# A selective scan in which TensorE makes part of the input products that GpSimd made alone

### What does this kernel compute?

```python
def _selective_scan(u, delta, A, Bm, Cm):
    ...
    def step(h, inp):
        ut, dt, bt, ct = inp
        dA = jnp.exp(dt[..., None] * A)
        h = dA * h + (dt * ut)[..., None] * bt[:, :, None, :]
        y = jnp.sum(h * ct[:, :, None, :], axis=-1)
        return (h, y)
    _, ys = jax.lax.scan(step, h0, (uT, dT, BT, CT))
...
xs = jnp.concatenate([x_hwwh, jnp.flip(x_hwwh, axis=-1)], axis=1)
x_dbl = jnp.einsum('bkdl,cd->bkcl', xs, x_proj_weight)
dts = jnp.einsum('bkrl,kdr->bkdl', x_dbl[:, :, :R], dt_projs_weight)
delta = jax.nn.softplus(dts + dt_projs_bias[None, :, :, None])
out_y = _selective_scan(xs, delta, A, Bs, Cs)
```

### What does the change do?

In units with k = 2 and n of at least 1 (15 of 64), TensorE makes g. A table of 128 x 1,024 for each state and image, eight diagonal blocks that hold B, lies in DRAM: it is zeroed in the stage before, its diagonals are filled in the first two tiles, and a table is loaded for each state of each tile. Once a tile, TensorE transposes delta x of direction 2 and ScalarE copies it to SBUF. Eight matmuls of 128 x 128 then write g of the unit into dA[0], and ScalarE's exp goes into the ring of g instead; VectorE's recurrence reads both with their roles exchanged. GpSimd leaves these units out. Some preparation steps of TensorE stand at other units, and two constants are now bf16.

```diff
-    STEPS_AT = (3, 7, 11, 15)
+    STEPS_AT = (2, 6, 10, 14)
...
-    ADD_AT = (18, 26, 34, 42)
+    TERMS_AT = {18: (0, 1), 20: (2,), 21: (3,), 22: (4,)}
+    TERMS_PERIOD = 8
...
+    MADE = 2
+    TURN_AT = 3
...
+    def made(i):
+        return i % NK == MADE and i >= NK
...
-        pick = a.sb("pick", [P, P])
-        ones = a.sb("ones", [P, HF])
+        pick = a.sb("pick", [P, P], BF16)
+        ones = a.sb("ones", [P, HF], BF16)
...
+            def fill_diagonal(b, n):
+
+                there = tables[b * (NS - 1) + n - 1].rearrange("p (m c) -> (p m c)", m=BLOCKS)
+                there = bass.AP(there.tensor, there.offset, [[L + 1, P], [P, BLOCKS]])
+                sp.dma_start(there, xdbl_dram[RK + n, b, :].rearrange("(m p) -> p m", p=P),
+                             allow_slow_non_contiguous=True).then_inc(diagonals, 16)
+
+            def load_table(t, n):
+                b = place(t)[0]
+                sp.dma_start(table[:, n % 2], tables[b * (NS - 1) + n - 1]).then_inc(table_loaded[n % 2], 16)
...
+            def make_g(n):
+                for m in range(BLOCKS):
+                    mm = pe.matmul(dA[0][:, m * P:(m + 1) * P], dtu_t[:, m * P:(m + 1) * P],
+                                   table[:, n % 2, m * P:(m + 1) * P], start=True, stop=True, skip_group_check=True)
+                return mm
...
                     for i in range(U):
                         n, k = i // NK, i % NK
+                        if k == 0 and n:
+
+                            pe.wait_ge(scanned, t * U + (i + 1 + RING))
+                            pe.wait_ge(table_loaded[n % 2], t * (16 * (NS // 2 - 1 + n % 2)) + 16 * ((n + 1) // 2))
+                            make_g(n).then_inc(g_made, 1)
                         if k == 0:
 
                             pe.wait_ge(c_done, t * NS + (n + 1))
+                        if i == 0:
+                            pe.wait_ge(dtu_ready, t * NK + (MADE + 1))
+                            flipped(states, dtu[:, MADE], True, True).then_inc(dtu_flipped, 1)
+                            pe.wait_ge(dtu_turned, t + 1)
...
-                        act.wait_ge(scanned, t * U + (i - 1 + RING))
+                        if made(i):
+
+                            act.wait_ge(h_used, t * U + (i + 1 + USED - RING))
+                        else:
+                            act.wait_ge(scanned, t * U + (i - 1 + RING))
...
-                        act.activation(dA[i % 2][:], delta[:, s, k], ACT.Exp,
+                        act.activation(g[:, i % RING] if made(i) else dA[i % 2][:], delta[:, s, k], ACT.Exp,
                                        scale=a_par[:, s, k * NS + n:k * NS + n + 1]).then_inc(exp_ready, 1)
+                        if i == TURN_AT:
+                            act.wait_ge(dtu_flipped, t + 1)
+
+                            act.wait_ge(g_made, t * MADE_UNITS + 1)
+                            act.activation(dtu_t[:], states[:], ACT.Identity).then_inc(dtu_turned, 1)
...
+            def recur(i, k, t):
+                v.wait_ge(exp_ready, t * U + (i + 1))
+                if made(i):
+                    v.wait_ge(g_made, t * MADE_UNITS + (i // NK + 1))
+                    x, y = g[:, i % RING, L - 1::-1], dA[i % 2][:, L - 1::-1]
+                    v.tensor_tensor_scan(x, x, y, 0.0, ALU.mult, ALU.add).then_inc(scanned, 1)
+                    return
```

More of the change, by code:

```diff
@@ L160, in _, with scan_inputs @@
             mm.then_inc(spread, 1)
-def scan_inputs(nc, sems, xn, w_in, w_xproj, taps, xc_dram, z_dram, xdbl_dram):
+def scan_inputs(nc, sems, xn, w_in, w_xproj, taps, xc_dram, z_dram, xdbl_dram, tables):
+    BLANK = 512
+    BLANKS = NB * (NS - 1) * L // JT // BLANK
+    blanks = tables.rearrange("n p c -> (n p c)").rearrange("(j p r c) -> j p r c", j=JT, p=P, c=BLANK)
     with ExitStack() as ctx:
@@ L176, in scan_inputs @@
         zero = a.sb("zero", [P, HF], BF16)
+        blank = a.sb("blank", [P, BLANK])
         ps = [a.ps(f"ps{i}", [P, L]) for i in range(2)]
@@ L181, in scan_inputs @@
         x_stored = [sems(f"pin_x_stored{i}") for i in range(NB)]
-        projected, evacuated, tapped, conv_done, xc_ready, tile_done, zeroed, xd_ready, xd_stored = (
-            sems(f"pin_{n}") for n in ("projected", "evacuated", "tapped", "conv_done", "xc_ready",
-                                       "tile_done", "zeroed", "xd_ready", "xd_stored"))
+        projected, evacuated, tapped, conv_done, xc_ready, tile_done, zeroed, xd_ready, xd_stored, blanked, wiped = (
+            sems(f"pin_{n}") for n in ("projected", "evacuated", "tapped", "conv_done", "xc_ready", "tile_done", "zeroed",
+                                       "xd_ready", "xd_stored", "blanked", "wiped"))
         block = ctx.enter_context(nc.Block())
@@ L208, in _ @@
             load(1, 1)
+            sp.wait_ge(blanked, 1)
             with sp.Fori(0, JT // 2 - 1) as pair:
@@ L215, in _ @@
                     load(jj + s + 2, s)
+                    sp.dma_start(blanks[jj + s], blank[:].unsqueeze(1).to_broadcast([P, BLANKS, BLANK])) \
+                        .then_inc(wiped, 16)
             for j in range(JT - 2, JT):
                 store(j)
+                sp.dma_start(blanks[j], blank[:].unsqueeze(1).to_broadcast([P, BLANKS, BLANK])).then_inc(wiped, 16)
             for b in range(NB):
@@ L223, in _ @@
             sp.wait_ge(xd_stored, 16)
+            sp.wait_ge(wiped, 16 * JT)
         @block.tensor
@@ L294, in _ @@
             v.memset(zero[:], 0.0).then_inc(zeroed, 1)
+            v.memset(blank[:], 0.0).then_inc(blanked, 1)
             v.memset(pad[:].rearrange("p b h w -> p (b h w)"), 0.0).then_inc(conv_done, NB)
@@ L314, in _, with scan @@
                                                        tapped if t < 8 else conv_done, 1)
-def scan(nc, sems, ident_in, w_dt, params, xc_dram, xdbl_dram, y_dram):
+def scan(nc, sems, ident_in, w_dt, params, xc_dram, xdbl_dram, tables, y_dram):
     U = NK * NS
@@ L348, in scan, with pooled, slot_freed @@
     DIAG_AT = 40
+    MADE = 2
+    TURN_AT = 3
     USED = RING + 1
     ADDED = NS
+    def made(i):
+        return i % NK == MADE and i >= NK
+    MADE_UNITS = sum(made(i) for i in range(U))
+    POOL_UNITS = U - MADE_UNITS
+    def pooled(i):
+        return sum(not made(m) for m in range(i + 1))
+    def slot_freed(n):
+        return n - PR if n >= PR else n - (NS - PR) if n < NS - PR else n - NS
     def turned(ap):
@@ L385, in scan @@
         prod = a.sb("prod", [P, PR, L])
-        yt = a.sb("yt", [P, L])
+        table = a.sb("table", [P, 2, L])
+        dtu_t = a.sb("dtu_t", [P, L])
+        yt = t_u[:, NK - 1]
         dA = [a.ps(f"dA{i}", [P, L]) for i in range(2)]
@@ L392, in scan @@
         b_loaded = [sems(f"scan_b_loaded{i}") for i in range(2)]
+        table_loaded = [sems(f"scan_table_loaded{i}") for i in range(2)]
         (wiped, cleared, const_loaded, steps_loaded, c_loaded, c_turned, c_ready, dts_ready, raw, decayed, plus_one, logged,
          summed, delta_ready, dtu_ready, exp_ready, g_ready, scanned, turned_back, h_used, c_done, p_done, d_ready, skipped,
-         a_made, y_evac, y_stored) = (
+         a_made, y_evac, y_stored, diagonals, dtu_flipped, dtu_turned, g_made) = (
              sems(f"scan_{n}") for n in ("wiped", "cleared", "const_loaded", "steps_loaded", "c_loaded", "c_turned", "c_ready",
@@ L398, in scan @@
                                          "dtu_ready", "exp_ready", "g_ready", "scanned", "turned_back", "h_used",
-                                         "c_done", "p_done", "d_ready", "skipped", "a_made", "y_evac", "y_stored"))
+                                         "c_done", "p_done", "d_ready", "skipped", "a_made", "y_evac", "y_stored",
+                                         "diagonals", "dtu_flipped", "dtu_turned", "g_made"))
         block = ctx.enter_context(nc.Block())
@@ L437, in _ @@
             load_b(1)
+            for n in range(1, 4):
+                fill_diagonal(0, n)
             load_channels(1)
@@ L442, in _ @@
                 for n in range(NS):
-                    sp.wait_ge(g_ready, U * t + NK * n + NK + 1)
+                    sp.wait_ge(g_ready, POOL_UNITS * t + pooled(NK * n + NK - 1) + 1)
                     if t * NS + n + 2 < TILES * NS:
                         load_b(t * NS + n + 2)
-                    if n == 3:
+                    if n + 1 < NS:
+                        if n == 0:
+                            sp.wait_ge(g_made, t * MADE_UNITS + 1)
+                        elif t or n > 1:
+                            sp.wait_ge(g_made, t * MADE_UNITS + n)
+                        if t == 0:
+                            sp.wait_ge(diagonals, 16 * min(n + 3, NS - 1))
+                        elif t == JT and n == 0:
+                            sp.wait_ge(diagonals, 16 * NB * (NS - 1))
+                        load_table(t, n + 1)
+                    if t == 0 and n + 4 < NS:
+                        fill_diagonal(0, n + 4)
+                    if t == 1 and n:
```

(67 more changed lines are left out.)

### What did one profiled run look like?

One profiled execution on the slowest core, in us unless ns is written; L12 is line 12 of the kernel. 1 busy time (PEld: TensorE's weight loads), 2 busy tenths in 40 slices (PEclk: granted clock), 3 DMA queues, 4 the chain that ended last, 5 costly groups with the idle time before them and its releaser, 6 DMA issues. The chain is left out here.

```text
span 7974.6 us, 82976 instructions
## 1 busy us (share of the span) xinstructions
PE 6539.4 (82%) x27725; PEld 3974.6 (50%) x27762; DVE 5707.2 (72%) x4670; ACT 4472.4 (56%) x4663; POOL 4241.2 (53%) x1818
## 2 busy tenths in 40 slices
PE   8997777777777777777777777989778889799998
PEld 3434565555555555555655554434344434345554
DVE  5545999999999999999999996421399479303551
ACT  1116777777777777777777773201388345103550
POOL 0005999999989999998999993100000058100000
PEclk9998998889999898998989898999899989899999
DMA  2121111111111111111111113101311100122112
GB/s 85 61 74 42 56 59 56 58 59 59 57 56 59 56 57 60 60 56 56 61 53 61 58 56 135 63 21 42 42 32 30 44 4 0 41 71 67 46 41 75
DMA packets 192738, 432.98 MB, mean 54 GB/s; under 512 B 70635, under 2 KB 75243, under 8 KB 192188
## 3 DMA queue, kind: packets, MB, share of 16 engines
q1 hardware_dynamic: 192396, 428.64, 16.6%
HBM read 341.15 MB, written 87.43 MB: 54 GB/s over the span
## 5 line engine op out<-in xcount | busy, mean ns | idle before, releaser
L700 POOL TENSOR_TENSOR scan_g<-scan_b_row,scan_dtu 128x1024 f32<-128x1024 f32 x1536 | 3590.8, 2379 | 338.6 <-PE scan_states L475 325.3
L711 DVE TENSOR_TENSOR_SCAN scan_dA<-scan_dA,scan_g 128x1024 f32<-128x1024 f32 x768 | 1758.3, 2289 | 206.4 <-ACT scan_dA L636 203.6
L636 ACT ACTIVATE scan_dA<-scan_delta,scan_a_par 128x1024 f32<-128x1024 f32 x1536 | 1702.8, 1117 | 310.4 <-DVE scan_g L711 286.3
L711 DVE TENSOR_TENSOR_SCAN scan_g<-scan_dA,scan_g 128x1024 f32<-128x1024 f32 x768 | 1743.4, 2270 | 96.7 <-ACT scan_dA L636 96.7
L475 PE MATMUL scan_states<-scan_ident,scan_g 128*128 128x128 f32 x6144 | 974.2, 310 | 816.9 <-DVE scan_prod L717 805.8
L475 PEld LDWEIGHTS scan_states<-scan_ident,scan_g 128*128 128x128 f32 x6144 | 823.6, 162 | 1084.3 <-issue 1057.6
L475 PE MATMUL scan_states<-scan_ident,scan_back 128*128 128x128 f32 x6144 | 947.8, 305 | 168.4 <-ACT scan_back L597 164.8
L597 ACT ACTIVATE scan_back<-scan_dA 128x1024 f32<-128x1024 f32 x769 | 786.4, 1023 | 517.3 <-DVE scan_dA L711 514.7
L475 PEld LDWEIGHTS scan_states<-scan_ident,scan_back 128*128 128x128 f32 x6144 | 810.8, 158 | 407.4 <-ACT scan_back L597 298.8
L690 POOL TENSOR_TENSOR scan_dtu<-scan_delta,scan_xc 128x1024 f32<-128x1024 f32 x96 | 252.5, 2630 | 675.3 <-ACT scan_delta L594 670.6
L1500 DVE TENSOR_REDUCE att_top<-att_ps_s 128x1 f32<-128x1024 f32 x320 | 390.7, 1221 | 245.7 <-PE att_ps_s L1401 212.0
(11 more groups left out here) (196 smaller groups left out, 8469.3 us busy)
## 6 DMA issues: line engine op xcount, KB each, us to landing
scan_b_row<-xdbl_dram SPq DMA_DIRECT2D x384, 512.0 KB, 3.6
scan_xc<-xc_dram SPq DMA_DIRECT2D x25, 512.0 KB, 3.2
y_dram<-scan_yt SPq DMA_DIRECT2D x25, 512.0 KB, 5.5
z_dram<-pin_zt SPq DMA_DIRECT2D x24, 512.0 KB, 2.7
xc_dram<-pin_xc SPq DMA_DIRECT2D x24, 512.0 KB, 4.0
out_y<-y_dram SPq DMA_DIRECT2D x4, 3072.0 KB, 11.1
out_z<-z_dram SPq DMA_DIRECT2D x4, 3072.0 KB, 12.4
proj_o<-o SPq DMA_DIRECT2D x8, 1536.0 KB, 6.6
```

Source lines behind the costliest of these rows:

```text
L636: act.activation(dA[i % 2][:], delta[:, s, k], ACT.Exp, scale=a_par[:, s, k * NS + n:k * NS + n + 1]).then_inc(exp_ready, 1)
L700: pool.tensor_tensor(turned(unit) if k % 2 else plain(unit), plain(b_row[:, n % 2]), plain(dtu[:, k]), ALU.mult).then_inc(g_ready, 1)
L711: v.tensor_tensor_scan(x if k % 2 else y, x, y, 0.0, ALU.mult, ALU.add).then_inc(scanned, 1)
```

### How fast was the old version?

| | before |
|---|---|
| time, median of 3 runs | 7974.01 us (7971.97 to 7977.81) |
| profiled execution, its time | 7976.43 us |
| profiled execution, its span | 7974.6 us |
| mean granted TensorE clock | 0.925 |
| TensorE (PE) busy | 6539.4 us, 82% |
| VectorE (DVE) busy | 5707.2 us, 72% |
| ScalarE (ACT) busy | 4472.4 us, 56% |
| GpSimd (POOL) busy | 4241.2 us, 53% |

### What did the forecast say?

VectorE was taken to bound the scan, with 165 us of work in a tile of about 176.5 us. The terms 1.9 + 2 + 0.8 - 1.5 gave 3.2 us a tile, 77 us over 24 tiles: 8050 us, range 7920 to 8170.

### Did it help?

Change in run time: +0.48%.

The changed kernel takes 8012.43 us (8011.17 to 8021.65, 5 runs) against 7977.81 us (7971.97 to 7979.62, 5 runs) of the kernel before beside it: ratio 1.0048, 95% interval [1.0033, 1.0062], 34.6 us slower. Its profiled span is 8010.2 us, before 7974.6.

What follows compares the result with a forecast made beforehand.

Steps and rivals of the forecast that it cites:

- The tile's start: At a tile's start TensorE is held until ScalarE has copied the transposed delta x: 0.8 us a tile lost.
- One more make of g behind the products at the tile's end: Beside products going back at a tile's end, where VectorE already waits 1.86 us for TensorE: 1.9 us a tile lost.
- four groups of terms: Bursts of TensorE's work in a tile; g's makes behind them were to cost 0.5 us each, 2 us a tile.
- Earlier steps: TensorE's steps placed earlier should remove waits like VectorE's 0.82 us plus some shorter ones: 1.5 us a tile saved.
- What the change removes lies beside the path: In the scan, the 15 GpSimd products of 2.38 us a tile that are removed do not set the time.
- A busier TensorE runs at a better clock: In the scan, TensorE's added work raises its clock; part of the way to 7900 us, without its own size.
- a faster end: TensorE's work fits its gaps, better clock, 3 us a tile off VectorE's idle time: 7900 us; chance of faster 0.28.
- The sum of 3.2 a tile: Net loss forecast in the scan: 1.9 + 2 + 0.8 - 1.5 = 3.2 us a tile, 77 us over 24 tiles.

### Why was the prediction right, and where its terms were not?

The forecast was slower, 8050 us within 7920 to 8170; 8012.43 us was measured, 34.6 us slower where the sum gave 77. The direction and the bound were right: VectorE sets the pace, its recurrences kept their 2.27 to 2.30 us, and taking products from GpSimd did not shorten its waits for ScalarE. The direction is in part luck: it comes from the one term that the forecast put far too low.

**The main cause** is the once-a-tile transposing of delta x, which TensorE needs in order to make g, with TensorE held until ScalarE has copied the result. With it, VectorE takes 13.86 us from a tile's unit 2 to its unit 6 instead of 10.47, 81 us over 24 tiles. With the transposing and the copy left out alone, that stretch took 10.72 us and the kernel 7943.83 us, where the changed kernel takes 8012.43 and the kernel before, beside that run, 7984.2. The makes of g, which were the visible new work, are not the cause: with those left out alone the stretch still took 13.75 us and the kernel 8037.11 us, though TensorE's clock fell in that run as well.

The terms of the forecast, in us a tile:
- The tile's start was put at 0.8, for TensorE held until ScalarE has copied delta x. The stretch grew by 3.4, of which leaving the transposing out gives back 3.1. The mechanism was right and the size wrong by a factor of four: the hold is the whole round, 3.24 us in the tile shown, with 1.97 us for the transposing itself, 1.02 us for the copy and the hand-overs between, and all of it reaches VectorE, since ScalarE's evacuation of y and the exp that VectorE needs stand behind it in order. TensorE has just stood 3.67 us there and transposes at a granted clock of 0.50, the lower level (eight blocks take 1.04 to 1.09 us at the higher). The kernel before shows the same pause and the same 1.97 us at that place, so this could have been read ahead. With the last product of the tile before moved ahead of the transposing, the kernel still took 7988.36 us, so some two thirds of what leaving it out gives back stayed lost.
- One more make of g behind the products at the tile's end was put at 1.9. It costs 0.35: the new wait of 2.22 us takes the place of the old 1.95 us wait for the transposes. The sixteen transposes ahead of it take 1.91 us instead of 3.25, at the higher clock, which pays for most of the make's 1.95 us.
- 0.5 was put behind each of four groups of terms. Two of them cost 0.47 each, before units 34 and 50; ahead of the other two makes VectorE has just waited 2.1 us for ScalarE, at units 23 and 39 and in both kernels, so the make is done in time.
- Earlier steps were to save 1.5; states 1 to 4 (units 6 to 22) gained 1.93. The steps also have to stand there: with them put back alone the kernel took 8148.79 us, since they then stand ahead of the makes.
- "What the change removes lies beside the path" failed in one place. VectorE scales a 128 x 128 diagonal once a tile, and that took 2.28 us in the kernel before, with GpSimd's product running, and 0.286 us in the changed one. State 9 (units 38 to 42), where the scaling stands, gained 1.77 us a tile, 43 us. With GpSimd kept as busy as before, and nothing else changed, the scaling took 2.42 us and the kernel 8067.17 us. The wait was in the profile before as busy time of VectorE, so a sum of idle times couldn't show it; a 128 x 128 scaling as long as a recurrence over 128 x 1,024 could have.
- "A busier TensorE runs at a better clock" was right, as a part of the way it gave to a faster end: 0.97 in the scan instead of 0.90, and 0.87 with the makes left out. It pays at the tile's end, not at the hold, where the granted clock is 0.50 as before.

The sum of 3.2 a tile stands against 1.6 measured (39 us over the 24 tiles, 34.6 us in the medians). It came no further off because errors cancelled: the hold was under-counted by 2.6, the gains by 2.2, the makes over-counted by 2.6, and 0.6 of small waits was not counted. Had the hold cost the 0.8 of the forecast and all else what it did, the sum would have been 1.0 a tile on the faster side.

What stays open: in most states the short wait of VectorE before the first odd direction is 0.24 us instead of 0.16, some 1 us a tile. It shows in every kernel here in which TensorE makes g or only signals it, also with GpSimd kept busy, and in neither version of the kernel before; what causes it was not found.

### What carries over to other kernels?

A hand-over that goes from one engine to a second and back, once per tile, can cost its whole round and not only the second engine's part: here 3.24 us of transposing, copy and hand-overs, because both engines had work queued behind it that the bounding engine waited for. Look at the tile's boundary, read there what the first engine's work takes when it comes out of idle time, and ask which of the queued operations the bounding engine needs next. When an off-path engine is relieved, compare the durations of small operations on the bounding engine with their size, for a wait for a shared port hides in busy time: in the kernel before, moving one such operation to ScalarE alone was worth 79 us (52 from the wait, 27 from a stretch at the end of the tile in which TensorE kept the higher clock). The whole change without its transposing was worth 40 us.

### What did the runs show of the hardware that was not expected?

- A scaling by VectorE from SBUF to SBUF ended with GpSimd's running product: 128 x 128 in float32 took 2.28 us (before) and 2.42 us (GpSimd kept busy) in all 24 tiles, and 0.286 us where no GpSimd product ran. Recurrences and products with one operand in PSUM showed no such difference.
- Leaving work out of TensorE did not make the kernel faster: with 15 makes of g a tile left out its granted clock went from 0.97 to 0.87, a block of eight transposes after a pause of 2.74 us took 1.97 instead of 1.04 to 1.09 us, and the time was 8037.11 us, against 8012.43 with the makes. The two durations stand nearly 2 to 1, as the chip's two levels, 1.2 and 2.4 GHz, do.
- Eight float32 matmuls of 128 x 128 took 1.95 us, nearly the 1.88 us of two matmuls with 512 columns each, and twice the eight transposes of the same blocks.
